# Layer 0 of a two-layer attention kernel: every probability tile transposed by 32x32 turns and transfers, split in pairs, and rescaled from PSUM

**Profiler page.** How to read it: one execution, slowest core, us unless ns; L and a number is a source line. 1 busy time by engine, 2 the same in 40 slices (tenths; PEclk the granted TensorE clock), 3 DMA queues, 4 the chain that set the end, 5 groups by cost and what they waited for, 6 DMA issues and landing times.

```text
span 3464.9 us, 48138 instructions
## 1 busy us (share of the span) xinstructions
PE 3192.1 (92%) x13320; PEld 2245.5 (65%) x13320; DVE 2690.2 (78%) x3409; ACT 2262.8 (65%) x3785; POOL 1516.2 (44%) x1877
## 2 busy tenths in 40 slices
PE   6999998999899999899989999989998999999998
PEld 4777775555577777556567777655656777765554
DVE  6777777888777777788877777688887777768888
ACT  3676766666476667666657676666655767666664
POOL 1455554333246454533324555543332555554333
PEclk9999999999999999999999999999999999999999
DMA  2333230000323232000023333200013332320001
GB/s 77 76 72 73 70 73 5 0 0 9 99 69 75 67 75 69 1 0 0 30 84 71 72 72 73 61 0 0 0 37 84 72 72 70 72 57 0 0 0 49
DMA packets 303556, 163.29 MB, mean 47 GB/s; under 512 B 35554, under 2 KB 298338, under 8 KB 302946
## 3 DMA queue, kind: packets, MB, share of 16 engines
q1 hardware_dynamic: 302208, 161.88, 18.7%
q10 hardware_dynamic: 1250, 0.23, 0.0%
HBM read 19.37 MB, written 8.39 MB: 8 GB/s over the span
## 4 chain that ended last, share of the span: by engine, by line
PE 50%; DVE 19%; issue 15%; POOL 10%; ACT 4%; DVEq 1%; ACTq 0%; SPq 0%; POOLq 0%; DMA 0%
PE score_slot L486 12%; PE bank_pair L638 8%; PE score_slot L578 7%; DVE st L990 6%; POOL operands_r L1306 4%; PE bank_pair L522 4%; POOL work L1324 4%; PE bank_pair L524 3%; DVE st L1030 3%; PE bank_pair L523 3%; PE bank_pair L508 3%; PE bank_pair L648 3%; DVE operands_r L1100 2%; DVE acc L1093 2%; ACT work L761 2%
## 5 line engine op out<-in xcount | busy, mean ns | idle before, releaser
L1306 POOL TENSOR_TENSOR operands_r<-acc,operands_r 128x512 fp32r<-128x512 f32 x512 | 648.4, 1289 | 847.5 <-ACT operands_r L778 847.4
L486 PE MATMUL score_slot<-operands_r 128*128 128x512 f32 x3072 | 818.7, 404 | 38.9 <-DVE operands_r L936 25.1
L761 ACT ACTIVATE work<-score_slot,st 128x1024 f32<-128x1024 f32 x488 | 544.9, 1117 | 410.9 <-DVE st L990 404.1
L750 ACT ACTIVATE work<-score_slot,st 128x1024 f32<-128x1024 f32 x512 | 571.2, 1116 | 243.2 <-DVE st L1030 235.2
L1030 DVE TENSOR_REDUCE st<-score_slot 128x1 f32<-128x1024 f32 x496 | 598.6, 1212 | 135.3 <-PE score_slot L486 132.3
L990 DVE TENSOR_REDUCE st<-score_slot 128x1 f32<-128x1024 f32 x488 | 595.8, 1221 | 87.1 <-PE score_slot L578 75.1
L486 PEld LDWEIGHTS score_slot<-operands_r 128*128 128x128 f32 x3072 | 552.1, 189 | 163.9 <-DVE operands_r L936 33.5
L578 PE MATMUL score_slot<-operands_r 128*128 128x512 f32 x1952 | 618.3, 439 | 43.2 <-ACT work L761 29.9
L638 PE MATMUL bank_pair<-work,g_whole 128*128 128x512 f32 x1024 | 481.7, 595 | 34.9 <-POOL g_whole L1362 34.9
L578 PEld LDWEIGHTS score_slot<-operands_r 128*128 128x128 f32 x1952 | 351.8, 188 | 245.1 <-ACT work L761 96.0
L522 PE MATMUL bank_pair<-operands_r 128*128 128x512 f32 x1024 | 443.6, 433 | 63.4 <-POOL operands_r L1306 58.3
(11 more groups left out here) (152 smaller groups left out, 3602.8 us busy)
## 6 DMA issues: line engine op xcount, KB each, us to landing
acc<-work SPq DMA_DIRECT2D x2048, 64.0 KB, 2.0
work<-in_x SPq DMA_DIRECT2D x20, 512.0 KB, 6.9
x_residual<-in_x SPq DMA_DIRECT2D x4, 2048.0 KB, 7.7
out<-x_residual SPq DMA_DIRECT2D x16, 512.0 KB, 2.6
wk_sb<-wk_t ACTq DMA_DIRECT2D x1, 64.0 KB
setup_only<-wo_t ACTq DMA_DIRECT2D x1, 64.0 KB
setup_only<-wq_t SPq DMA_DIRECT2D x1, 64.0 KB
setup_only<-wv SPq DMA_DIRECT2D x1, 64.0 KB
```

Of the source, the lines that this page charges most:

```text
L486: ins = mm(s[:, c * N:(c + 1) * N], a[:, t * P:(t + 1) * P], kk[:, q * QW + c * N:q * QW + (c + 1) * N], start=first, stop=last)
L750: act.activation(dst, home.bank[:, :], ACT.Exp, bias=nm, accum_out=z).then_inc(home.s_free, 1)
L761: act.activation(f[:, q, t, :], home.bank[:, :], ACT.Exp, bias=nm1[:, q, t:t + 1], accum_out=z1[:, q, t:t + 1]).then_inc(home.s_free, 1)
L1306: pool.tensor_tensor(in_blocks(ptl[i]), swapped_tile(q, j), in_blocks(pth[i].bitcast(F32)), ALU.subtract).then_inc(s_lod["P"], 1)
```

**Timings so far.**

| | value |
|---|---|
| median time of 3 runs | 3469.34 us (3467.16 to 3470.47) |
| time of the profiled execution | 3466.62 us |
| span of the profile | 3464.9 us |
| TensorE busy (matmul) | 3192.1 us, 92% |
| VectorE busy | 2690.2 us, 78% |
| ScalarE busy | 2262.8 us, 65% |
| GpSimd busy | 1516.2 us, 44% |
| transfers of layer 0 (`acc<-work`) | 2048 of 64.0 KB, median 2.0 us from issue to landing |

**Reference program.**

```python
# layer 0 (N = 4, Cc = 128, L = 4096)
xn = group_norm(x, gamma, beta)
q, k, v = conv1x1(xn, wq, bq), conv1x1(xn, wk, bk), conv1x1(xn, wv, bv)
scores = jnp.einsum('ncl,ncm->nlm', q, k) * scale
weights = jax.nn.softmax(scores, axis=-1)
attn = jnp.einsum('nlm,ncm->ncl', weights, v)
x = x + conv1x1(attn, wo, bo)
# layer 1 (CI = 64)
theta, phi, g = (jnp.einsum('oc,bcn->bon', w, xf) + b[:, None] for each)
attention = jax.nn.softmax(jnp.einsum('bci,bcj->bij', theta, phi), axis=-1)
out = jnp.einsum('oc,bcn->bon', W_w, jnp.einsum('bci,bij->bcj', g, attention))
return x + out + W_b
```

**Change tried.** All 8 key tiles of a quarter go by VectorE's block transposes (now 128x1024 in one instruction) and by the 16 quadrant transfers of a quarter (now 128 KB each); TensorE's transposes, and with them the split on VectorE, are gone. ScalarE and GpSimd split two tiles in one instruction (128x1024). The sum over keys lags up to two quarters behind the scores (`B-2`). `swapped` takes all of `acc` and a quarter of `work`. The projection of q and the weights move from the score slots to `bank_pair0`, which no longer holds transposes. The rescale product is two 128x1024 instructions on VectorE that read the weights from PSUM; ScalarE's copies of them and GpSimd's 128x2048 product are gone. The q projection of later groups reads the residual with the norm's gain folded into the weights. In the orders, S is a score tile, B (before: T, V, B, C) a transpose or a step of the sum over keys, E an exponential, J and H high parts, D and L low parts, M a maximum, R a block transpose, P a product, W weights, Y of GpSimd a step of the rescale.

```diff
-JD = 4
-ND = MT - JD
-RUN = ND * WROW
-RING_A, RING_B = 2, 4
-PT_RING = RING_A + RING_B
-LOW_BY = ("PPPP", "PPPP", "PPPP", "PPPP")
-LOWS = {k: "".join(LOW_BY).count(k) for k in "VP"}
-NPE = NQ * JD // 2
+RUN = MT * WROW
+PAIRS = MT // 2
+NPAIR = NQ * PAIRS
+RING = 3
+RING_SLOT = [n % RING for n in range(NPAIR - 1)] + [1]
+RING_BACK = [next(d for d in range(1, NPAIR + 1) if RING_SLOT[(n - d) % NPAIR] == RING_SLOT[n]) for n in range(NPAIR)]
+PV_CREDIT = max(RING_BACK)
+LO_CREDIT = 2 * PAIRS
 SWAPS = [(a, c) for r in range(4) for a, c in ((0, r), (2, (r + 2) % 4), (1, (r + 1) % 4), (3, (r + 3) % 4))]
-assert len(set(SWAPS)) == 16 and JD * P == N
-PE_ORDER_0 = ("T0 S0 S1 C3 B4 T1 V0 B5 S2 T2 S3 B6 V1 B7 T3 V2".split(),
-              "S0 T0 S1 C3 T1 V0 T2 S2 B4 B5 S3 B6 V1 V2 B7 T3".split(),
-              "S0 T0 S1 C3 B4 V0 B5 T1 S2 B6 B7 T2 S3 V1 T3 Q V2 Y".split(),
-              "T0 S0 S1 C3 T1 B4 B5 V0 B6 W0 S2 T2 T3 S3 B7 W1 V1 V2 W2".split(),
-              "C3 B4 B5 B6 B7".split())
-ACT_ORDER_0 = ("J4 J5 H0 E0 E1 J6 H1 J7 H2 E2 O E3 H3".split(),
-               "H0 J4 J5 E0 J6 J7 H1 E1 H2 E2 E3 O H3".split(),
-               "J4 H0 J5 J6 E0 J7 E1 H1 H2 E2 E3 Q H3 O Y".split(),
-               "J4 J5 H0 X J6 E0 J7 E1 H1 W0 H2 E2 O E3 W1 H3 W2".split(),
-               "J4 J5 J6 J7 O".split())
-DVE_ORDER_0 = ("M0 L0 M1 R0 C M2 L1 R1 L2 R2 M3 R3 L3".split(),
-               "L0 M0 R0 M1 M2 R1 L1 L2 M3 R2 R3 L3".split(),
-               "M0 L0 M1 R0 R1 L1 M2 L2 M3 R2 R3 Q Y L3".split(),
-               "N M0 L0 M1 R0 Z L1 R1 W M2 M3 L2 L3 R2 R3".split(),
-               "".split())
-POOL_ORDER_0 = ("D4 D5 D6 D7 Y0 Y1".split(),
-                "D4 D5 D6 Y2 Y3 D7".split(),
-                "D4 D5 D6 D7".split(),
-                "D4 D5 D6 D7 X".split(),
-                "D4 D5 D6 D7 Y0 Y1 Y2 Y3".split())
+assert len(set(SWAPS)) == 16
+PE_ORDER_0 = ("S0 B-2 S1 B-1 B0 S2 B1 S3".split(),
+              "W2 B-2 S0 B-1 S1 B0 S2 S3 B1".split(),
+              "B-2 S0 S1 B-1 S2 B0 S3 Q B1 Y B2".split(),
+              "S0 S1 B-1 S2 W0 S3 B0 B1 W1".split(),
+              "B-2 B-1 B0 B1 W2 B2 B3".split())
+ACT_ORDER_0 = ("E0 J2 E1 O2 J3 E2 E3 J4".split(),
+               "O2 J1 E0 J2 E1 E2 J3 E3 J4 J5".split(),
+               "E0 J2 E1 E2 O2 J3 Q E3".split(),
+               "J0 Y J1 X E0 E1 W0 J2 O2 E2 J3 E3 J4 J5".split(),
+               "J2 O2 J3 O1".split())
+DVE_ORDER_0 = ("M0 M1 P1 R0 M2 R1 C M3 R2 R3".split(),
+               "M0 M1 P2 R0 M2 R1 M3 R2".split(),
+               "R-1 M0 M1 M2 R0 R1 M3 R2 Q".split(),
+               "R-1 Y N M0 M1 Z W0 M2 M3 R0 R1 R2 R3".split(),
+               "P1 P2".split())
+POOL_ORDER_0 = ("D0 D1 D2 D3".split(),
+                "D0 D1 D2 Y1 D3".split(),
+                "D0 D1 Y2 D2 D3 Y3".split(),
+                "D0 D1 X D2 D3".split(),
+                "D0 D1 D2 D3 Y1 Y2 Y3".split())
...
+        p0_first = f[:, 2, :, :]
+        swapped = [acc[:, :].rearrange("p (t a c) -> p t a c", t=NT, a=4),
+                   f[:, 2, :, :].rearrange("p t (a c) -> p t a c", a=4)]
...
+        def swapped_pair(n):
+            q, m = n // PAIRS, n % PAIRS
+            c = slice(m * 2 * WROW, (m + 1) * 2 * WROW)
+            both = swapped[q % 2].rearrange("p t a c -> p (t a) c")[:, :, c]
+            return both.rearrange("p x (n c) -> p n x c", c=WROW)
...
-            def swap_blocks(b, g, q):
+            def swap_blocks(b, g, q, first):
                 gi = Groups(sp, b, g, NG)
-                sp.wait_ge(s_tr, gi(NQ * NT, (q + 1) * NT))
+                turned = sp.snap(gi(NQ * NT, (q + 1) * NT))
+                sp.wait_ge(s_tr, turned)
+                sp.wait_ge(s_lod, turned)
+                if first and q == 1:
+                    sp.wait_ge(s_ex[0], swap_count(gi, 0))
+                p = p0_first if first and q == 0 else p0[q % 2]
                 for a, c in SWAPS:
-                    src = p0[q % 2][a * WROW:(a + 1) * WROW, :, JD * P + c * RUN:JD * P + (c + 1) * RUN]
+                    src = p[a * WROW:(a + 1) * WROW, :, c * RUN:(c + 1) * RUN]
                     sp.dma_start(swapped[q % 2][c * WROW:(c + 1) * WROW, :, a, :], src).then_inc(s_ex[q % 2], 16)
...
-                def transpose(n):
-                    q, j = n // MT, n % MT
-                    k = q * JD + j
-                    if j == 0:
-                        for t in range(NT):
-                            u = U_G0 + score_use_0(q - 1, t) if q else PREV_ALL[t]
-                            wait_given_up(pe, uses, u)
-                    pe.wait_ge(s_lo[k % 2], gi(NPE, CREDIT + k // 2))
-                    for t in range(NT):
-                        ins = pe.transpose(t_bank[k % 2][:, t * P:(t + 1) * P],
-                                           p0[q % 2][:, t, j * P:(j + 1) * P], ident[:, :])
-                    ins.then_inc(s_t[k % 2], 1)
+                pair0 = Pair0(pe, b, g, last)
                 def pv(n):
-                    q, j = n // MT, n % MT
-                    k = q * JD + j
-                    if j == 0:
+                    q, m = n // PAIRS, n % PAIRS
+                    if m == 0:
                         pe.wait_ge(s_oev[q % 2], gi(2, CREDIT + q // 2))
-                    if j < JD:
-                        pe.wait_ge(s_lo[k % 2], gi(NPE, CREDIT + k // 2 + 1))
-                    else:
-                        pe.wait_ge(s_lod[LOW_BY[q][j - JD]], low_count(gi, q, j))
-                    ob, c, i = o_bank[q % 2], slice(n % NM * P, (n % NM + 1) * P), ring_at(q, j)
-                    mm(ob, vh[:, c], pth[i], start=(j == 0), stop=False)
-                    mm(ob, vl[:, c], pth[i], start=False, stop=False)
-                    mm(ob, vh[:, c], ptl[i], start=False, stop=(j == MT - 1)).then_inc(s_pv[i], 1)
+                    pe.wait_ge(s_lod, lo_count(gi, n))
+                    ob, i = o_bank[q % 2], RING_SLOT[n]
+                    for h in range(2):
+                        c, rows = slice((2 * n % NM + h) * P, (2 * n % NM + h + 1) * P), slice(h * N, (h + 1) * N)
+                        mm(ob, vh[:, c], pth[i][:, rows], start=(m == 0 and h == 0), stop=False)
+                        mm(ob, vl[:, c], pth[i][:, rows], start=False, stop=False)
+                        ins = mm(ob, vh[:, c], ptl[i][:, rows], start=False, stop=(m == PAIRS - 1 and h == 1))
+                    ins.then_inc(s_pv, 1)
...
                 def hi(n):
-                    q, j = n // MT, n % MT
-                    k = q * JD + j
-                    i = ring_at(q, j)
-                    act.wait_ge(s_pv[i], pv_count(gi, q, j))
-                    if j < JD:
-                        act.wait_ge(s_t[k % 2], gi(NPE, CREDIT + k // 2 + 1))
-                        act.activation(pth[i], t_bank[k % 2], ACT.Copy).then_inc(s_hi, 1)
-                    else:
-                        act.wait_ge(s_ex[q % 2], swap_count(gi, q))
-                        act.activation(in_blocks(pth[i]), swapped_tile(q, j), ACT.Copy).then_inc(s_hid, 1)
+                    i = RING_SLOT[n]
+                    act.wait_ge(s_pv, pv_count(gi, n - RING_BACK[n]))
+                    act.wait_ge(s_ex[n // PAIRS % 2], swap_count(gi, n // PAIRS))
+                    act.activation(in_blocks(pth[i]), swapped_pair(n), ACT.Copy).then_inc(s_hid, 1)
...
-                def weights_out(j):
-                    u = U_G0 + w_use(j, last)
-                    wait_full(act, uses, u)
-                    act.wait_ge(s_h2, gi(1, CREDIT + 0))
-                    act.activation(wb[:, (j - 1) * QW:j * QW], slot[u % 2][:, :], ACT.Copy).then_inc(s_free[u % 2], 1)
...
-                    if t == 0:
-                        act.wait_ge(s_t[1], gi(NPE, CREDIT + q * (JD // 2)))
-                        if not (first and q == 0):
-                            act.wait_ge(s_ex[(q - 1) % 2], swap_count(gi, q - 1))
+                    if t == 0 and not (first and q == 0):
+                        act.wait_ge(s_ex[(q - 1) % 2], swap_count(gi, q - 1))
...
-            def turn_blocks(q, t):
-                tile = p0[q % 2][:, t, JD * P:MT * P]
+            def turn_blocks(p, t):
+                tile = p[:, t, :]
...
-                def lo(n):
-                    q, j = n // MT, n % MT
-                    k = q * JD + j
-                    i = ring_at(q, j)
-                    if j < JD:
-                        dve.wait_ge(s_hi, gi(NQ * JD, k + 1))
-                        dve.tensor_tensor(ptl[i], t_bank[k % 2], pth[i].bitcast(F32),
-                                          ALU.subtract).then_inc(s_lo[k % 2], 1)
-                    elif LOW_BY[q][j - JD] == "V":
-                        dve.wait_ge(s_hid, gi(NQ * ND, q * ND + j - JD + 1))
-                        dve.tensor_tensor(in_blocks(ptl[i]), swapped_tile(q, j), in_blocks(pth[i].bitcast(F32)),
-                                          ALU.subtract).then_inc(s_lod["V"], 1)
+                pair0 = Pair0(dve, b, g, last)
...
+                def weigh(j, prev):
```

(176 more changed lines are left out.)

104 lines of the change are left out of this document (57 added, 47 removed).

**Effect.** Run time went down by 5.2%.

The changed kernel took 3288.23 us (median of 4 runs, 3284.73 to 3290.6) against 3468.25 us of the kernel before on the same chip: a ratio of 0.9482, interval 0.9466 to 0.9498, or 180 us less.

The account below looks back on a forecast made before the run. TensorE was taken to bound layer 0: 45 to 49 us of work plus 4 to 5 us of waits gives 52.3 us a group, 5.5 less. Over 32 groups that is 176 us: 3469 - 176 = 3293 us, range 3195 to 3400.

Parts of the forecast that it names:

- TensorE's transposes: Layer 0: removing 64 transposes a group takes 6 to 9.4 us from TensorE, leaving 45 to 49 us of work.
- the waits, and what sets them: Layer-0 group: some 4 to 5 us of waits left beside TensorE's work, giving 52.3 us a group.
- GpSimd's 4.6 us of relief: Layer-0 group: GpSimd loses 4.6 us and gains 20.6 us of splits, from 30.1 to 46 us.
- The size of a group: Layer 0: 83 maxima in 300 us, 16 to a group, so 57.8 us a group; 5.5 us less expected.
- Ends of an image are about even.: Ends of each image: GpSimd has longer splits there but a shorter rescale, so about no change.
- The loads of the other engines: Layer-0 group after the change: VectorE 45 us, GpSimd 46 us, on engines that had room.
- Held by their issue, not by bytes: Layer-0 transfers: twice the bytes, in runs of 1024 bytes instead of 512, should take about as long.
- The rival, held by bytes at 97 GB/s and 4380 us in all: Layer-0 transfers: a quarter takes 21.6 us, a group 86 us; chance of slower by over 0.2%: 0.13.

Follow-up runs that it names:

- run 1873: Not a run label: 1873 ns is the longest time, in the changed kernel's run, of the 128x16 instructions in VectorE's last small weights step; that kernel took 3288.23 us.

**Why the prediction was right, and where its sum was wrong.**

The forecast was 3293 us, the time 3288 us. The direction was right, and so was the engine that bounds a group. But TensorE's transposes, on which the forecast rested, carry about half of the gain. A second part of like size, a wait of TensorE behind a long instruction on GpSimd, was in no term. That the sum came within 5 us is partly luck: a saving taken as too small a group and one taken as reached in too many groups cancelled.

**The main cause.** A layer-0 group fell from 58.6 to 51.2 us, by two causes of like size and a rest. (1) TensorE lost its transposes, 6.0 us of work a group. That is worth 2.7 us of the group for all of them in the new arrangement (51.2 against 53.9 us with the load put back: 3375 us), and 2.7 us for three quarters of them in the old one (58.6 against 55.9 us: 3391 us). (2) GpSimd lost its product of 128x2048, 4.6 us once a group, which held up the splits that TensorE waits for: 1.9 us of TensorE's 3.1 idle us a group came within some 10 us of its end, and were gone with the product cut short. With it cut short in the old kernel a group took 56.2 us (2.4 us less, 3400 us). Both together gave 53.7 us (3328 us, 137 of the 180 us). The last quarter of the transposes and everything else in the change (slots, order, splits in pairs) gave the remaining 2.5 us a group, 2.2 of them in TensorE's busy time; these were not taken apart, and of them only 40 us reached the end.

**The step that failed: the waits, and what sets them.** The prediction put a new group at TensorE's work of 45 to 49 us plus 4 to 5 us of waits that it did not derive. The work came out at 47.9 us and the waits at 3.3. The waits were not a remainder that stays by itself. In the old kernel, with 4.9 us less work on TensorE, they rose from 3.1 to 5.3 us, the growth being above all in waits for exponentials. A different part of them, 1.7 us, went when the product was cut short as well, and 3.6 were left. The prediction booked that product only as GpSimd's 4.6 us of relief, not as a wait of TensorE.

**In the changed kernel the product would cost more still.** With it put back on GpSimd there, between two splits of the second stage, the time was 3422 us, against 3465 us of the kernel before on that chip, which leaves 43 of the 180 us. GpSimd's busy time would have fitted into the group by sum (44 + 4.6 us in 51.2), yet TensorE stood still for 4.2 us in a stretch behind it, and its clock then fell to the lower level, in 47 stretches with 211.5 us against 16 with 59.1 us. Why it is dearer there than in the old kernel, where it cost 2.4 us a group, is open: the splits behind it are of two tiles, and the product also stands at another place in the order.

**The size of a group.** The prediction counted maxima in 300 us and got 57.8 us; from one reciprocal to the next it is 58.6. It forecast 5.5 us less a group and 7.4 came: too little by a quarter.

**"Ends of an image are about even."** They were not. 32 x 7.4 us is 237 us, and 180 arrived. In the first image the first interval was 53.8 us, its last 54.2, the five between 51.1 or 51.2. The way from the last group of an image to the first of the next grew twice, by 6.3 and 6.4 us, and shrank once, by 0.7 us, though it too holds a group of layer 0. In the first group of every image TensorE stood still for 5.0 or 5.1 us behind the first split of two tiles, and layer 1 reached its fifth exponential 27.7 to 28.1 us after the last group's reciprocal and not 24.4. The lower clock is part of it: the third image has no such stretch in its first interval, which is 51.9 us and not 53.8. The changed kernel spends 59.1 us at the lower clock, the old one 38.2. So the saving of a group was taken as 1.9 us too small, 61 us over 32 groups, and the ends as 57 us too good: two misses that cancelled.

**The loads of the other engines.** VectorE was put at 45 us a group and had 44.6, GpSimd at 46 and had 43.9 (a split of two tiles takes 2.4 us, less than two of one at 1.29). These held.

**The transfers.** "Held by their issue, not by bytes" was right: transfers of 64 and of 128 KB both follow each other at 0.64 to 0.65 us, 16 take 10.4 us, and the rate went from 97 GB/s to 200. The rival, held by bytes at 97 GB/s and 4380 us in all, is refuted by this.

**The port between VectorE and GpSimd** appears in no term of the sum. In the changed kernel the last small step of the weights on VectorE, two instructions of 128x16, took 1011 ns each in the mean (150 to 420 us; the longest of the run 1873), where the old kernel's took 171 ns in the median and 891 at most. In a middle group TensorE waited 1.1 us for them, a third of its 3.3 us of idle time. Such delays are not new: two other 128x16 steps took 1286 and 885 ns (medians) in the old kernel, 636 and 1008 now. With half of the transfers left out, one such instruction took 5.24 us, until GpSimd's second split in a row ended, TensorE stood still for 4.4 us behind it, and the kernel became 19 us slower (3307 us). The Trainium skill, SBUF — State Buffer, in "SBUF: two separate sides", has VectorE instructions with two SBUF inputs and GpSimd instructions that read SBUF share one pair of ports as an exclusive lock for a whole instruction. The trace agrees with a lock, and here the wait was longer than one instruction of GpSimd.

**What to carry to other kernels.**

Where the busiest engine idles 5% of its time, look up what it waits for before subtracting work from it: work that goes can come back as waits (4.9 us out, 2.7 us gained), and a long instruction on a lightly loaded engine can cost as much as a load on the busiest one. Put such an instruction where nothing in order behind it is urgent, or on another engine. Count what a group saves for the middle groups only, and read the ends of a repeated stage by themselves.

**What the runs showed of the hardware.**

- A transfer that is issued on SyncE's queue costs 0.65 us of the queue whether it carries 64 or 128 KB in as many runs (512 or 1024 bytes): twice the bytes, with the DMA engines at 71% over a group instead of 30%, lengthened the queue's work by nothing. From issue to landing the median went from 2.0 to 2.3 us.
- Less can be slower: with half of the transfers left out the kernel was 19 us slower; GpSimd's instructions stood without a gap, and a 128x16 instruction of VectorE took 5.24 us, until the second split in a row ended.
- A standstill of TensorE of 4.2 us (product back on GpSimd, 24 times in the run) or 4.4 us (half of the transfers, 21 times) was followed each time by a stretch at the 1.2 GHz level, a granted clock of 0.50. The Trainium skill, TensorE: Matmul & The Clock Gate, in "What's actually happening", says that the default is throttled and activity releases it. The runs agree as far as they go: with TensorE busy for 53.90 of 53.90 us the granted clock was 1.00, and so it was in a group of 51.2 us whose longest wait was 1.1 us.
